# RWKV-6 token mixing with a routed expert layer: mixing and bookkeeping operations moved from VectorE to ScalarE and GpSimd

## The edit

ScalarE drains the eight mixes from PSUM, with `mu` added as bias; GpSimd multiplies by `xx`, adds `x`, and also makes `xx`. The low parts of `hid` and `V` are still subtracted on VectorE, but read `pa` in PSUM and not a copy in SBUF; their bank is handed back after that subtraction, and they stand one place earlier. The layernorm offsets go to ScalarE (one operation for `-mean`, and four of one column each), and the running count `seen` goes to GpSimd.

```diff
-        LATER = {"hid": 3, "V": 3, "B": 3}
+        LATER = {"hid": 2, "V": 2, "B": 3}
...
-                                if f == 0 and h == 0 and k != 1:
-                                    pe.wait_ge(hid_split, stage_value(i, 2, 1 + hp))
+                                if f == 0 and h == 0 and k == 0:
+                                    pe.wait_ge(hid_split, stage_value(i, 1, 1))
+                                if f == 0 and h == 0 and k == 2:
+                                    wait_drained(pe, i, "hid")
...
+                    wait_from(pe, seen_set, stage_value(i, 1, 0))
...
-                if s == AT["x1"] + 1:
-                    wait_drained(dve, i, "x1")
-                    wait_from(dve, a_full, stage_value(i, NA, 0))
-                    dve.tensor_tensor(xx[:], xT[:, :, 0:TC], xT[:, :, 1:TC + 1], ALU.subtract).then_inc(xx_done, 1)
-                for f, n in enumerate(MIXES):
-                    for h in range(NH):
-                        if s == AT[f"m{n}{h}"] + 1:
-                            dve.wait_ge(xx_done, stage_value(i, 1, 1))
-                            dve.wait_ge(a_full, stage_value(i, NA, FA[f"m{n}{h}"] + 1))
-                            if n == "r":
-                                dve.wait_ge(a_full, stage_value(i, NA, FA["dw"] + 1))
-                            dve.scalar_tensor_tensor(xm[:, XM_OF[n], h, :], pa_of(f"m{n}{h}"), mu[:, f, h:h + 1],
-                                                     xx[:, h, :], ALU.add, ALU.mult
-                                                     ).then_inc(drained_sem(f"m{n}{h}"), 1)
                 if s == AT["hid"] + LATER["hid"]:
-                    dve.wait_ge(hid_split, stage_value(i, 2, 1))
-                    dve.tensor_tensor(hid_parts[:, 1, :], hid[:], hid_parts[:, 0, :].bitcast(F32), ALU.subtract
-                                      ).then_inc(hid_split, 1)
+                    dve.wait_ge(hid_split, stage_value(i, 1, 1))
+                    dve.tensor_tensor(hid_parts[:, 1, :], pa_of("hid"), hid_parts[:, 0, :].bitcast(F32), ALU.subtract
+                                      ).then_inc(drained_sem("hid"), 1)
                 for h in range(NH):
                     if s == AT[f"V{h}"] + LATER["V"]:
                         dve.wait_ge(v_high, stage_value(i, NH, h + 1))
-                        wait_drained(dve, i, f"V{h}")
-                        dve.tensor_tensor(v_parts[:, 1, h, :], v_full[:, h, :], v_parts[:, 0, h, :].bitcast(F32),
-                                          ALU.subtract).then_inc(v_low, 1)
+                        dve.wait_ge(v_kept, stage_value(i, NH, h + 1))
+                        dve.tensor_tensor(v_parts[:, 1, h, :], pa_of(f"V{h}"), v_parts[:, 0, h, :].bitcast(F32),
+                                          ALU.subtract).then_inc(drained_sem(f"V{h}"), 1)
...
-            def invert(i, k, which):
+            def invert(i, which):
                 dve.wait_ge(root_done, stage_value(i, 2, which + 1))
                 dve.reciprocal(rstd[:, which, :], rstd[:, which, :]).then_inc(s_dve, 1)
-                chain(i, k + 1)
-                dve.scalar_tensor_tensor(offset[:, which, :], mv[:, which, :, 0], -1.0, rstd[:, which, :],
-                                         ALU.mult, ALU.mult).then_inc(s_dve, 1)
...
+                    wait_from(dve, seen_set, stage_value(i, 1, 0))
+                    dve.tensor_reduce(fresh[:], hits[:].rearrange("p t e -> p e t"), AX.X, ALU.add
+                                      ).then_inc(fresh_set, 1)
+                    chain(i, HITS_AT + 2)
                     dve.tensor_reduce(pos[:], scratch[:], AX.X, ALU.add).then_inc(c_drained, 1)
-                    dve.tensor_tensor(seen[:], seen[:], fresh[:], ALU.add).then_inc(s_dve, 1)
...
-                    act.activation(hid[:], pa_of("hid"), ACT.Tanh).then_inc(drained_sem("hid"), 1)
-                    wait_drained(act, i, "hid")
-                    act.activation(hid_parts[:, 0, :], hid[:], ACT.Copy).then_inc(hid_split, 1)
+                    act.activation(pa_of("hid"), pa_of("hid"), ACT.Tanh).then_inc(hid_set, 1)
+                    act.wait_ge(hid_set, stage_value(i, 1, 1))
+                    act.activation(hid_parts[:, 0, :], pa_of("hid"), ACT.Copy).then_inc(hid_split, 1)
+                for f, n in enumerate(MIXES):
+                    for h in range(NH):
+                        if s == AT[f"m{n}{h}"]:
+                            drain(i, f"m{n}{h}")
+                            if n == "r":
+                                act.wait_ge(a_full, stage_value(i, NA, FA["dw"] + 1))
+                            act.activation(xm[:, XM_OF[n], h, :], pa_of(f"m{n}{h}"), ACT.Identity,
+                                           bias=mu[:, f, h:h + 1]).then_inc(drained_sem(f"m{n}{h}"), 1)
...
-                        act.activation(v_full[:, h, :], pa_of(f"V{h}"), ACT.Copy).then_inc(drained_sem(f"V{h}"), 1)
+                        act.activation(v_full[:, h, :], pa_of(f"V{h}"), ACT.Copy).then_inc(v_kept, 1)
...
+                        act.activation(minus_mean[:, which, :], mv[:, which, :, 0], ACT.Copy, scale=-1.0
+                                       ).then_inc(mean_kept, 1)
...
+                        act.wait_ge(mean_kept, stage_value(i, 2, which + 1))
+                        for t in range(TPC):
+                            act.activation(offset[:, which, t:t + 1], minus_mean[:, which, t:t + 1], ACT.Copy,
+                                           scale=rstd[:, which, t:t + 1]).then_inc(offset_set, 1)
+                        act.wait_ge(offset_set, stage_value(i, 2 * TPC, (which + 1) * TPC))
...
+                if s == AT["x1"] + 1:
+                    wait_drained(pool, i, "x0")
+                    wait_drained(pool, i, "x1")
+                    pool.wait_ge(x_moved, stage_value(i, 1, 1))
+                    wait_from(pool, a_full, stage_value(i, NA, 0))
+                    pool.tensor_tensor(xx[:], xT[:, :, 0:TC], xT[:, :, 1:TC + 1], ALU.subtract).then_inc(xx_done, 1)
+                    pool.wait_ge(xx_done, stage_value(i, 1, 1))
                 for f, n in enumerate(MIXES):
                     for h in range(NH):
                         if s == AT[f"m{n}{h}"] + 1:
                             wait_drained(pool, i, f"m{n}{h}")
                             m = xm[:, XM_OF[n], h, :]
+                            pool.tensor_tensor(m, m, xx[:, h, :], ALU.mult).then_inc(weighed, 1)
+                            pool.wait_ge(weighed, stage_value(i, MIX * NH, f * NH + h + 1))
                             pool.tensor_tensor(m, m, xT[:, h, 1:TC + 1], ALU.add).then_inc(mixed, 1)
...
+                    pool.wait_ge(fresh_set, stage_value(i, 1, 1))
+                    pool.tensor_tensor(seen[:], seen[:], fresh[:], ALU.add).then_inc(seen_set, 1)
```

More of the change, by code:

```diff
@@ L167, in time_mix @@
         xm = sb("xm", [P, 3, NH, TC])
-        hid = sb("hid", [P, TC])
+        e_raw = sb("e_raw", [P, TC])
         hid_parts = sb("hid_parts", [P, 2, TC], F32R)
@@ L192, in time_mix @@
         offset = sb("offset", [P, 2, TPC])
+        minus_mean = sb("minus_mean", [P, 2, TPC])
         logits = sb("logits", [P, TPC, E])
@@ L218, in time_mix @@
         v_high = sem("v_high")
-        v_low = sem("v_low")
         hid_split = sem("hid_split")
+        hid_set = sem("hid_set")
+        v_kept = sem("v_kept")
+        weighed = sem("weighed")
+        seen_set = sem("seen_set")
+        fresh_set = sem("fresh_set")
+        offset_set = sem("offset_set")
+        mean_kept = sem("mean_kept")
         v_stacked = sem("v_stacked")
@@ L312, in time_mix @@
         NCF = 10
-        LN1_AT = 2 * TPC + 2
-        X1_AT = LN1_AT + 2 * TPC + 2
+        LN1_AT = 2 * TPC + 1
+        X1_AT = LN1_AT + 2 * TPC + 1
         GAP_AT = X1_AT + 2 * TPC + 1
         HITS_AT = GAP_AT + 4
-        PUT_AT = HITS_AT + 12
+        PUT_AT = HITS_AT + 10
         NCH = PUT_AT
@@ L344, in stack_v @@
             def stack_v(i, par):
-                sp.wait_ge(v_low, stage_value(i, NH, NH))
+                wait_drained(sp, i, "V0")
+                wait_drained(sp, i, "V1")
                 for part in range(2):
@@ L725, in stage_c @@
                 if s == C_AT["norm1"]:
-                    invert(i, LN1_AT - 2, 0)
+                    invert(i, 0)
                 for k in range(2):
@@ L744, in stage_c @@
                 if s == C_AT["norm2"]:
-                    invert(i, X1_AT - 2, 1)
+                    invert(i, 1)
                 if s == C_AT["top"]:
@@ L775, in stage_c @@
                                           onehot[:, c], ALU.mult).then_inc(s_dve, 1)
-                    dve.tensor_reduce(fresh[:], hits[:].rearrange("p t e -> p e t"), AX.X, ALU.add).then_inc(s_dve, 1)
-                    chain(i, HITS_AT + 3)
+                    wait_from(dve, seen_set, stage_value(i, 1, 0))
+                    dve.tensor_reduce(fresh[:], hits[:].rearrange("p t e -> p e t"), AX.X, ALU.add
```

(13 more changed lines are left out.)

## What the kernel has to compute

```python
xx = shift(x) - x                                # the token before, minus the token
m = tanh((x + xx * time_maa_x) @ time_maa_w1)    # 4 groups of 32
mw, mk, mv, mr = m[f] @ time_maa_w2[f]
xw = x + xx * (time_maa_w + mw)                  # likewise xk, xv, xr
r, k, v = xr @ W_r, xk @ W_k, xv @ W_v
w = time_decay + tanh(xw @ time_decay_w1) @ time_decay_w2
S_t = exp(-exp(w_t)) * S_(t-1) + k_t v_t         # 16 heads, a 16 x 16 state each
y_t = r_t (S_(t-1) + u k_t v_t)
x1 = layernorm(x + (layernorm(y) * g + b) @ W_o)
# then: gate, softmax, the best 2 of 32 experts, at most 615 tokens each in order
# of arrival, gelu MLP of each expert, weighted sum, layernorm(x1 + sum)
```

## The kernel as it stood

| | |
|---|---|
| measured time, median of 3 | 2626.47 us |
| span of the profiled execution | 2630.3 us |
| TensorE matmul busy | 1993.7 us (76%) |
| VectorE busy | 1948.7 us (74%) |
| ScalarE busy | 980.0 us (37%) |
| GpSimd busy | 1340.5 us (51%) |

### Its profile

One profiled execution on the slowest core, in us unless ns is written; L12 is line 12 of the kernel. 1 busy time (PEld: TensorE's weight loads), 2 busy tenths in 40 slices (PEclk: granted clock), 3 DMA queues, 4 the chain that ended last, 5 costly groups with the idle time before them and its releaser, 6 DMA issues. The chain is left out here.

```text
span 2630.3 us, 34985 instructions
## 1 busy us (share of the span) xinstructions
PE 1993.7 (76%) x11174; PEld 1441.2 (55%) x11174; DVE 1948.7 (74%) x3235; ACT 980.0 (37%) x1663; POOL 1340.5 (51%) x762
## 2 busy tenths in 40 slices
PE   5646777777677777776765389999999999999930
PEld 2213333333233333333332289999998989999930
DVE  4959999999999999999999256566555556555514
ACT  2113323333233233332232154555444444444415
POOL 3625656656655666666665325554444445445440
PEclk9878988898889888988886589999999999999975
DMA  3941112201110111111110145454444445444427
GB/s 90 230 98 54 27 34 56 57 24 48 40 55 24 46 37 54 32 37 36 43 54 15 35 128 115 123 128 108 102 114 100 106 107 117 107 109 111 97 22 257
DMA packets 221672, 209.08 MB, mean 79 GB/s; under 512 B 61916, under 2 KB 201312, under 8 KB 221600
## 3 DMA queue, kind: packets, MB, share of 16 engines
q1 hardware_dynamic: 133200, 164.29, 22.4%
q0 software_dynamic: 77824, 34.89, 8.5%
q10 hardware_dynamic: 10576, 9.13, 1.0%
HBM read 118.65 MB, written 75.24 MB: 74 GB/s over the span
## 5 line engine op out<-in xcount | busy, mean ns | idle before, releaser
L1040 POOL TENSOR_TENSOR prod<-S,rT 128x2048 f32<-128x2048 f32 x128 | 537.9, 4203 | 311.5 <-DVE S L820 310.3
L820 DVE TENSOR_TENSOR_SCAN S<-wT,S,vb 128x512 f32<-128x512 f32 x512 | 624.9, 1262 | 0.0
L1314 POOL DMA_INDIRECT sums<-ye,sum_at x160 | 352.6, 2204 | 517.0 <-DMA sums<-ye,sum_at 347.2
L1249 PE MATMUL down<-w_parts,h_parts 128*128 128x256 f32 (+1 forms) x3840 | 484.8, 288 | 47.3 <-DVE ye L1394 47.0
L1249 PEld LDWEIGHTS down<-w_parts,h_parts 128*128 128x128 f32 (+1 forms) x3840 | 476.2, 190 | 53.0 <-DVE ye L1394 50.1
L1233 PE MATMUL up<-x_parts,w_parts 128*128 128x308 f32 x3072 | 464.7, 308 | 1.5 <-DVE x_parts L1342 1.5
L1233 PEld LDWEIGHTS up<-x_parts,w_parts 128*128 128x128 f32 x3072 | 440.0, 189 | 2.0 <-issue 1.8
L563 PE MATMUL vb<-v_stack,pick_v 128*128 128x512 f32 x512 | 217.1, 510 | 257.5 <-DVE S L820 218.9
L1284 ACT ACTIVATE h_full<-up,b_now 128x616 f32<-128x616 f32 x256 | 198.4, 775 | 495.3 <-PE up L1233 435.2
L1385 DVE TENSOR_TENSOR h_parts<-h_full,h_parts 128x616 fp32r<-128x616 f32 x256 | 210.3, 822 | 207.5 <-ACT h_parts L1284 197.5
L813 DVE TENSOR_TENSOR vb<-vb,kT 128x512 f32<-128x512 f32 x512 | 327.8, 685 | 33.6 <-PE vb L563 32.8
(11 more groups left out here) (168 smaller groups left out, 2505.7 us busy)
## 6 DMA issues: line engine op xcount, KB each, us to landing
w_raw<-in_L_ffn_w_dram SPq DMA_DIRECT2D x64, 1024.0 KB
expert_in_rows<-y_tok SPq DMA_DIRECT2D x10, 1957.5 KB, 28.0
xe<-expert_in_rows SPq DMA_DIRECT2D x32, 522.0 KB
v_stack<-v_parts SPq DMA_DIRECT2D x64, 256.0 KB, 4.5
x_tok<-in_L_attn_x_dram SPq DMA_DIRECT2D x16, 512.0 KB
x_res<-in_L_attn_x_dram SPq DMA_DIRECT2D x16, 512.0 KB, 3.5
sums<-x_row SPq DMA_DIRECT2D x16, 512.0 KB, 2.9
rows<-sums SPq DMA_DIRECT2D x16, 512.0 KB, 6.0
```

The costliest lines, as they stand in the source:

```text
L820: dve.tensor_tensor_scan(line[:, 1:TC + 1], wT[:, par, half, :], vb[:, p % 2, g, :], line[:, 0:1], ALU.mult, ALU.add).then_inc(scanned, 1)
L1040: pool.tensor_tensor(prod[:, q % 2], S[:, q % RING, :, 0:TC], rT[:, par, half, None, :].to_broadcast([P, QUAD, TC]), ALU.mult).then_inc(pr ...
L1249: last = pe.matmul(down[0:m, (par * TILES + t) % 2, 0:C], h_parts[:, hp, f, t * P:t * P + m], w2_parts[:, par, wp, f, :], start=(f, n) == ...
L1314: pool.indirect_dma_start(out=sums[:, :], out_offset=bass.IndirectOffsetOnAxis(ap=sum_at[0:m, par, t:t + 1], axis=0), in_=ye[0:m, par, t, ...
```

## Timing with the edit

The edit saved 2.4% of the run time.

The kernel took 2563.32 us (median of four runs, 2560.31 to 2571.39) against 2625.67 us for the kernel before beside it: a ratio of 0.9764, 95% interval 0.9732 to 0.9797. That is 62 us faster, less than half of the 160 us forecast, and above the range of 2390 to 2545 us.

What follows compares the result with a forecast made beforehand. VectorE, busy 1159.43 of 1200 us, was taken to bound token mixing. Of 13.7 us per chunk leaving it, 3 to 4 were discounted for GpSimd waits: 10 us gained, 160 over 16 chunks, so 2465 us, range 2390 to 2545.

Steps and rivals of the forecast that it cites:

- the sum of what leaves VectorE: Token mixing: operations leaving VectorE save 13.7 us per chunk, 219 us over 16 chunks, giving about 2407 us before any discount.
- the discount for new waits: Token mixing: late GpSimd mixes delay K, V and R and stop VectorE; some 3 to 4 us per chunk taken off.
- eight mixes: VectorE, per chunk: eight mixes of 0.734 us leave, saving 5.9 us.
- two offsets: VectorE, per chunk: two offsets of 1.207 us leave, saving 2.4 us, port waits included.
- the port wait of `hid`: VectorE, low part of `hid`: 2.7 us falls to 0.69 with one operand in PSUM, saving 2.0 us per chunk.
- the running count `seen`: VectorE, per chunk: `seen` leaves and its wait for GpSimd's port leaves with it, saving 3.4 us.
- Two terms that it left uncounted: VectorE, token mixing: `xx` and the V parts were left out of the 13.7 us per chunk.
- GpSimd holds up K: Token mixing: K, V and R wait on GpSimd's mixes, with GpSimd at 64 us in a cycle of 72.
- The feared slower outcome: Token mixing: GpSimd's two passes per mix delay K, V, R about 17 us per chunk, near 2680 us; slower at 0.06.

## Looking back

### Why the prediction was wrong in size

The prediction was 2465 us (2390 to 2545); the kernel took 2563.32 us. The direction held, and so did the reading of the kernel before: VectorE, busy for 1166.17 of 1268.10 us over 15 chunks, set the pace of the token mixing. The size failed in two terms, the sum of what leaves VectorE and the discount for new waits. Per chunk the sum was 13.7 us, and VectorE's busy time fell by 10.6; the discount was 3.7 us, and VectorE's idle time rose by 7.5. So 3.1 us arrived where 10 were forecast.

The main cause is that VectorE got the time back as waits: over those 15 chunks its busy time fell by 158.5 us and its idle time rose by 112.4 us. Two things made 65.9 us of that rise, and both were measured: the low part of `hid`, put one place earlier in VectorE's list, where its operand is not ready yet, and GpSimd's second pass on each mix, behind which TensorE's K and the next `vb` (the factor of VectorE's next product) stand. With `hid` back in its place and that pass left out, the kernel took 2486.38 us, 0.9473 of the kernel before against 0.9764, and VectorE's idle time over the same 15 chunks was 148.4 us, where it was 214.3 in the kernel after and 101.9 before. The other 46.5 us of the rise stand for the most part ahead of V's low parts and of `vb*kT`; what made them is not shown.

1. **What leaves VectorE: mostly right.** The prediction counted eight mixes (5.9 us per chunk), two offsets (2.4), the port wait of `hid` (2.0) and the running count `seen` (3.4). The first three left: in the kernel after `hid` takes 0.692 us where it took 2.73, and no operation that stays on VectorE took over the wait of the offsets. Two terms that it left uncounted gave about 1.9 us more: `xx` (1.20 us, now on GpSimd) and the V parts (1.05 us before and 0.69 after, two per chunk). Against that, the records of neighbouring operations overlap by nearly 0.1 us (in the kernel after one `hid` ends at 586.40 us and the product behind it starts at 586.32), so an operation that leaves frees a little less than its length.

2. **`seen`: wrong.** The prediction read its 3.4 us rightly as a wait for GpSimd, and then let the wait leave with the operation. It passed to the next operation that waits for the same: `one_more`, the addition of 1 to the ratio, grew from 0.157 to 3.41 us, and ended with `prod`, GpSimd's product of four states, as `seen` had. With `seen` alone moved the kernel before took 2624.78 us against 2626.42. So about 54 us of the forecast sum were not there. The Trainium skill says of this (SBUF — State Buffer, "SBUF: two separate sides") that the port pair which VectorE and GpSimd share is "an exclusive lock, not a bandwidth split", which VectorE's operations take with two SBUF inputs, against a GpSimd operation that reads SBUF, or in a two-port mode. The trace agrees for `hid`: with both operands in SBUF it took 2.73 us on the mean and with one in PSUM 0.692 us. `one_more` has one SBUF input and waited for the end of `prod` to within 0.04 us; by that section it would have to run in a two-port mode, which no run here shows.

3. **The discount: the term that was mis-sized.** The prediction took 3 to 4 us per chunk off the sum for waits behind GpSimd; 7.5 came. The largest part is ahead of the low part of `hid`, whose new place stood in the diff and whose wait the prediction put at nothing without a reason: from 200 to 1400 us VectorE stood still there for 54.5 us in 13 chunks, 4.2 us each, with a product ready behind it. With `hid` put back one place, that wait fell from 59.0 to 4.7 us over 15 chunks, but the kernel gained only some 20 us (2543.66 us), since 30.2 us came back ahead of `vb*kT` and 11.3 us ahead of a reciprocal that waits for ScalarE.

4. **GpSimd holds up K: right in kind.** GpSimd was busy for 60.6 us per chunk over the 15 chunks, where the prediction had 64, and still TensorE waited for it. With the pass that adds `x` left out, and the place of `hid` as in the change, the kernel took 2517.03 us, 46 us less. The pass itself is worth 140 us of GpSimd's time (1.092 us, 8 per chunk, 16 chunks), so a third of its time was on the path. Part of the 46 us may be TensorE's clock and not the pass: K's mean matmul took 837 ns in the kernel after and 687 ns without the pass, which for 8 matmuls in each of 16 chunks is an estimated 19 us of TensorE's time.

5. **Taking the waits at V away gained nothing.** VectorE waited 26.3 us ahead of V's low parts; with these put back one place as well as `hid`, the wait went, and the kernel took 2545.73 us, the same as with `hid` alone (2543.66). Why is not shown, and V was not put back with GpSimd's second pass left out, where the wait ahead of it still is 25.5 us with `hid` in its old place.

The feared slower outcome, GpSimd holding TensorE up for 17 us per chunk, did not come near: leaving the pass out gave back 46 us in all, 2.9 us per chunk.

### What to carry to other kernels

When an engine that sets the pace loses work, look at what each remaining entry of its list waits for, not only at what left: an entry one place too early hands the saving back, and the idle time ahead of each group shows it at once. Here a wait for another engine belonged to the moment and not to the operation; before booking such a wait as a gain, look for the next operation that would wait for the same while the other engine is still busy. Undo edits of such a change in pairs as well as alone, for a wait taken away at one place may return at the next.

### What the runs showed of the hardware

In the kernel after, TensorE ran much of K at the lower of its two clocks. The rows are K with the stretch ahead of it in one chunk, first of the kernel after, then of the kernel before. Each row has the window, its length, the busy us and count of TensorE's matmuls, of its weight loads, of VectorE, ScalarE and GpSimd, then the granted clock (1.00 is 2.4 GHz and 0.50 is 1.2 GHz), the DMA share and GB/s:

```profile
597.00:604.66 7.66, 4.41 (x14) 1.89 (x13) 6.98 (x17) 5.12 (x12) 7.50 (x6) 0.95 0.00 0
604.66:611.80 7.14, 7.14 (x15) 2.26 (x16) 5.57 (x6) 2.33 (x6) 6.98 (x5) 0.58 0.00 0
```

```profile
627.00:631.20 4.20, 2.57 (x6) 0.76 (x6) 4.14 (x5) 2.13 (x3) 1.11 (x2) 1.00 0.00 0
631.27:636.00 4.73, 4.73 (x18) 1.56 (x17) 4.69 (x7) 2.84 (x7) 4.73 (x2) 1.00 0.00 0
```

After 7.66 us in which TensorE was busy for 4.41, the granted clock was 0.58 while K ran; in the kernel before, after 4.20 us with 2.57 busy, it was 1.00. These are much the same shares, so the idle time right ahead of K does not tell the two apart, and what lowered the clock there is not shown. Over the 15 chunks the mean granted clock was 0.88 before and 0.87 after.

The mean matmul of K took 837 ns between 100 and 1250 us, against 618 before, with the same shape. Without GpSimd's second pass it took 687 ns, and with that pass left out and `hid` put back 831 ns, where TensorE waited only 6.3 us for GpSimd ahead of K in that stretch. So part of VectorE's wait for the `vb` behind K may be the clock; how much was not measured.
